# Row numbers copied four slots ahead, squares summed from two halves, and two slots' chains interleaved on VectorE

## The chip, the cores and the metric

The kernel runs on one core of a Trainium2 chip. The metric is the device time of one launch in microseconds (us). The kernel before took 510.49 us, the median of three runs (508.17, 510.49 and 514.8).

## What is computed

Two transformer layers over x of 4 x 512 tokens of width 128. Each layer adds a cross-attention to x and then a mixture of eight experts, of which every token takes two. The change touches the experts only:

```python
# layer 0: tokens x, expert e
h = gelu(x @ W1[e] + b1[e]);  y = h @ W2[e] + b2[e]
# layer 1
h = layernorm(relu(x @ W1[e] + b1[e])) * g1[e] + be1[e]
y = layernorm(relu(h @ W2[e] + b2[e])) * g2[e] + be2[e]
# both: out[t] = sum over the token's two experts of gate * y;  x = x + out
```

D is 128, the hidden width F is 512, and there are 8 experts.

## The kernel before, in words

There are 2048 tokens with two experts each, so 4096 rows. They are sorted by expert in HBM (the tensor `xslots`), each expert padded to a multiple of 128 rows, which gives at most 39 tiles of 128 rows. The program calls such a tile a slot (`NS` = 39). GpSimd scatters the rows into `xslots`; each row carries four more columns, the first of which is the number of the row of `yslots` to which its result must go. One layer's experts are a pipeline over the 39 slots, written out by hand as one instruction list per engine. Semaphores tie the lists together. Slot s takes these steps:

- SyncE (`load`, L423 to L428): waits until TensorE has transposed slot s-4 (`xst_done`) and until GpSimd has copied the row numbers of slot s-4 (`ret_ready`), then loads the 128 rows of slot s into one of four buffers `xs`. Behind it on the same queue `load_w1` (L418 to L421) loads W1 of the slot's expert, 256 KB, into one of four buffers.
- GpSimd (`copy_ids`, L545 to L549): copies the row numbers out of `xs` into one of four columns of `ret`. This waits for the load, and also for the scatter of slot s-4 to have landed (`returned`), because that scatter reads the same column of `ret`. In the list, `copy_ids` of slot s+2 stands ahead of `return_rows` of slot s.
- TensorE: transposes the rows (`turn_x`), makes the hidden tile with four matmuls (`hidden`) and the output with four more (`output`). Every fp32 matmul shows as two instructions in the trace. In layer 1 W2 has a 129th column of 1/F, so that column 128 of the output is the mean of h, and one more matmul with that column makes the mean of the squares from `hsum`. TensorE does turn(s+2), hidden(s+1), output(s) in this order.
- ScalarE: copies the transposed rows to SBUF (`turned_x`, L1025), applies Gelu or Relu with the bias in four instructions (`activate`, L1187). In layer 1 it also squares the hidden tile (`square_h`, L1194), takes the square root of the variance (`deviation_h`, L1198) and applies the second Relu (`activate_y`, L1202).
- VectorE: in layer 0 one instruction adds b2 (`finish`, L1729). In layer 1 it adds the squares 512 to 256 to 128 wide (`sum_h`, L1740 and L1741), reads mean and mean square (`variance_h`, L1733 and L1734), takes the reciprocal (L1745), scales and shifts the output (`shifted`, L1746), and for the second layer norm takes statistics and their sum (L1753, L1754) and scales into one of four buffers `ys` (`scaled`, L1755). In one pass the list does variance(s+1), sum(s+2), shifted(s+1), scaled(s). Every step that reads a result of VectorE itself waits for it on the spot (`chain`).
- GpSimd (`return_rows`, L537 to L541): waits for `ys`, and scatters the rows to `yslots` by the numbers in `ret`. `scaled` and `finish` wait for the scatter of slot s-4 before they write `ys` again.

Once in four slots each engine reads a packed table that tells the experts of the next four slots. After the last slot the results are fetched from `yslots` and added to x.

Of the kernel before, what the change touches and what calls it, by code (L numbers as in the profile page):

```python
# [19 lines left out]
P = 128  # L20
# [27 lines left out]
XBUF = 4  # L48
SUM0 = 32
# [81 lines left out]
def build(nc, d, out, xslots, yslots, sums_d, inv_d):  # L131
# [8 lines left out]
    with ctx:  # L140
# [179 lines left out]
        z_ready, relu_y_done = sem("z_ready"), sem("relu_y_done")  # L320
# [145 lines left out]
        def _(pool):  # L466
# [69 lines left out]
            def return_rows(k, s, j):  # L536

                m = r[k]
                n = j % XBUF
                wait_alone(pool, consts_ready, (m["y_ready"], s + 1), (m["ret_ready"], s + 1))  # L540
                gp.indirect_dma_start(out=yslots[:, :], out_offset=bass.IndirectOffsetOnAxis(ap=ret[:, n:n + 1], axis=0),  # L541
                                      in_=ys[:, n * RW:(n + 1) * RW], in_offset=None).then_inc(m["returned"][n], 16)

            def copy_ids(k, s, j):

                m = r[k]
                n = j % XBUF
                wait_alone(pool, consts_ready, (m["loaded"][n], uses(k, s, j) + 16), (m["returned"][n], uses(k, s, j)))
                gp.tensor_copy(ret[:, n:n + 1], xs[:, n * RW + D:][:, 0:1].bitcast(I32)).then_inc(m["ret_ready"], 1)  # L549

            def copy_and_return(k, s, j, left):

                if left > 2:
                    copy_ids(k, s + 2, j + 2)
                return_rows(k, s, j)

            for k in range(2):
                if k == 0:
                    for g in range(G):
# [5 lines left out]
                for s in range(2):  # L565
# [6 lines left out]
        def _(pe):  # L572
# [340 lines left out]
            def experts(k):  # L913
# [107 lines left out]
        def _(act):  # L1021
# [153 lines left out]
            def experts(k):  # L1175
# [24 lines left out]
                def activate_y(s, j):  # L1200
                    act.wait_ge(z_ready, s + 1)
                    sc_.activation(two(ya, j), two(ya, j), ACT.Relu).then_inc(relu_y_done, 1)  # L1202

                def tile(s, j, left, e, first=False):
# [12 lines left out]
                    if not first:  # L1217
                        activate_y(s - 1, j - 1)
# [14 lines left out]
                if k == 1:  # L1233
                    deviation_h(NS - 1)
                    activate_y(NS - 1, NS - 1)
# [55 lines left out]
        def _(dve):  # L1291
# [430 lines left out]
            def experts(k):  # L1722
# [8 lines left out]
                def variance_h(s, j):  # L1731
                    dve.wait_ge(m["y_done"], s + 1)
                    chain(v.tensor_copy(moments[:], ps[:, (4 + j % 2) * 512 + D:][:, 0:256].rearrange("p (a n) -> p a n", n=128)[:, :, 0]))  # L1733
# [3 lines left out]
                def sum_h(s, j):  # L1737
                    dve.wait_ge(squared, s + 1)
                    W(dve, m["y_done"], s - 1)
                    chain(v.tensor_tensor(halves, squares[:, 0:F // 2], squares[:, F // 2:F], ALU.add))  # L1740
                    v.tensor_tensor(two(hsum, j), halves[:, 0:P], halves[:, P:2 * P], ALU.add).then_inc(hsum_ready, 1)  # L1741

                def shifted(s, j, e):
                    dve.wait_ge(hsd_ready, s + 1)
                    chain(v.reciprocal(hrs[:, 2:3], hrs[:, 1:2]))  # L1745
# [3 lines left out]
                def scaled(s, j, e):  # L1749
                    o = ys[:, j % XBUF * RW:][:, 0:RW]  # L1750
                    W(dve, m["returned"][j % XBUF], uses(k, s, j))
                    dve.wait_ge(relu_y_done, s + 1)
                    chain(v.bn_stats(yst[:], two(ya, j)), consts_ready)  # L1753
                    chain(v.bn_aggr(o[:, D:D + 2], yst[:]))  # L1754
                    v.scalar_tensor_tensor(o[:, 0:D], two(ya, j), o[:, D:D + 1], at(g2_all, e, D),  # L1755
                                           ALU.subtract, ALU.mult).then_inc(m["y_ready"], 1)

                def tile(s, j, left, e):
# [7 lines left out]
                    if left > 1:  # L1766
                        shifted(s + 1, j + 1, e[1])
                    scaled(s, j, e[0])
# [3 lines left out]
                for s in range(NS):  # L1772
                    e = experts_by_slot(dve, s, packs)
                    if k == 1 and s == 0:
                        sum_h(0, 0)
                        variance_h(0, 0)
                        sum_h(1, 1)
                        shifted(0, 0, e[0])
# [130 lines left out]
```

## Time and profile before

| what | value |
|---|---|
| median of three runs | 510.49 us |
| the profiled execution, whole | 514.28 us |
| its span in the trace | 512.5 us |
| TensorE matmul busy | 404.1 us (79%) |
| VectorE busy | 288.3 us (56%) |
| ScalarE busy | 233.4 us (46%) |
| GpSimd busy | 166.7 us (33%) |
| layer 0's experts, from the first to the last L1729 | 182.9 to 265.3 us |
| layer 1's experts, from the first to the last L1755 | 377.6 to 491.7 us |

The profiled execution is the span plus 1.8 us around it. Busy shares are means over stages with different limits; the two expert stages are read by themselves.

### The profile page before, as it was taken

Reading aid. Unit: us, or ns where it says so; the run is one execution under the profiler, and the core shown is the slowest. Engines: PE = TensorE matmul, PEld = TensorE weight load, DVE = VectorE, ACT = ScalarE, POOL = GpSimd, SP = SyncE. Lnnn points to the kernel's source line nnn. Section 1 sums busy time; section 2 is a strip of 40 time slices with the busy share of each in tenths; the row PEclk is TensorE's granted clock in tenths of the full one; section 3 lists DMA queues with packets and bytes.
Section 4 is the critical chain, followed back from the end, with each engine's and each line's share of the span. In section 5 each row is a group of like instructions: output and inputs, shape, how many; then the busy total and the mean of one; then the engine's idle time right before and its main releaser. Section 6 shows DMA issues by size and latency. Waiting matters only on the chain. (4 is left out here: it accounts for less than half of the span.)

```text
span 512.5 us, 11176 instructions
## 1 busy us (share of the span) xinstructions
PE 404.1 (79%) x2727; PEld 290.8 (57%) x2743; DVE 288.3 (56%) x1228; ACT 233.4 (46%) x691; POOL 166.7 (33%) x285
## 2 busy tenths in 40 slices
PE   7896989999869599999996978784688877787710
PEld 3343334344658398888973555441477777787700
DVE  6962256766668711111116888766067756777646
ACT  2254334252312066556644323311288866888504
POOL 6100000032526335455550005556124344344320
PEclk9798999999879899999999788996899988999855
DMA  4736010102102456667626001113434544355236
GB/s 126 214 95 215 0 48 3 46 28 62 44 16 82 135 128 187 176 171 194 184 82 164 2 1 33 43 41 105 123 90 131 146 127 131 102 152 132 68 85 188
DMA packets 52886, 52.50 MB, mean 102 GB/s; under 512 B 7843, under 2 KB 38135, under 8 KB 52823
## 3 DMA queue, kind: packets, MB, share of 16 engines
q1 hardware_dynamic: 46056, 41.29, 30.4%
q0 software_dynamic: 4544, 9.61, 5.4%
q10 hardware_dynamic: 2223, 0.90, 0.7%
q8 instruction: 24, 0.39, 0.3%
q14 instruction: 39, 0.32, 0.2%
HBM read 38.68 MB, written 13.08 MB: 101 GB/s over the span
## 5 line engine op out<-in xcount | busy, mean ns | idle before, releaser
L541 POOL DMA_INDIRECT yslots<-v_heads,ret x78 | 80.1, 1027 | 99.9 <-issue 30.0
L1187 ACT ACTIVATE v_heads<-ps,vec_t 128x128 f32<-128x128 f32 x312 | 89.2, 368 | 42.2 <-PE ps L576 41.1
L576 PE MATMUL ps<-w,v_heads 128*128 (+1 forms) x702 | 95.7, 277 | 4.6 <-DVE v_heads L1741 2.6
L576 PEld LDWEIGHTS ps<-w,v_heads 128*128 128x128 f32 x702 | 88.8, 196 | 8.9 <-DVE v_heads L1741 6.0
L576 PE MATMUL ps<-xs_t,w 128*128 128x128 f32 x624 | 88.8, 288 | 0.0
L576 PEld LDWEIGHTS ps<-xs_t,w 128*128 128x128 f32 x624 | 81.3, 203 | 0.0
L533 POOL DMA_INDIRECT xslots<-rows,row_both x32 | 31.0, 968 | 125.3 <-DVE row_both L1584 94.4
L576 PE MATMUL ps<-pick,nothing 128*128 128x512 bf16 x205 | 54.7, 422 | 7.4 <-DVE packed_i L1618 6.7
L1729 DVE TENSOR_TENSOR v_heads<-ps,b_all 128x128 f32<-128x128 f32 x39 | 11.4, 292 | 77.4 <-PE ps L576 75.5
L579 PE MATMUL ps<-ident,xs 128*128 128x128 f32 x78 | 25.2, 323 | 33.8 <-DMA xs<-xslots 32.8
L533 POOL DMA_INDIRECT xslots<-v_heads,row_both x32 | 30.8, 961 | 61.6 <-DVE row_both L1584 44.1
L1395 DVE TENSOR_REDUCE neg_max<-ps 128x8 f32<-128x616 f32 x32 | 25.3, 798 | 33.8 <-PE ps L576 33.6
L1053 ACT ACTIVATE probs<-ps,mask_bias 103x1024 f32<-103x1024 f32 (+1 forms) x24 | 25.7, 1111 | 35.5 <-PE ps L576 35.5
L576 PEld LDWEIGHTS ps<-pick,nothing 128*128 128x128 bf16 x213 | 22.6, 109 | 33.2 <-issue 9.4
L1025 ACT ACTIVATE xs_t<-ps 128x128 f32<-128x128 f32 x78 | 21.8, 279 | 32.7 <-PE ps L579 32.5
L579 PEld LDWEIGHTS ps<-ident,xs 128*128 128x128 f32 x78 | 12.1, 156 | 40.4 <-DMA xs<-xslots 39.1
L576 PE MATMUL ps<-nothing 128*128 128x512 bf16 x89 | 28.6, 431 | 3.2 <-POOL nothing L469 1.4
L576 PE MATMUL ps<-k_heads,xn_both 32*128 32x308 f32 x128 | 24.7, 487 | 5.6 <-DVE neg_max L1395 4.5
L1025 ACT ACTIVATE k_heads<-ps 128x512 f32<-128x512 f32 (+4 forms) x21 | 12.9, 620 | 34.0 <-PE ps L579 18.2
L549 POOL COPY ret<-xs 128x1 int32<-128x1 int32 x78 | 15.1, 193 | 35.6 <-DMA yslots<-v_heads,ret 20.1
L576 PE MATMUL ps<-xn_both,k_heads 32*103 32x512 f32 (+1 forms) x96 | 24.4, 624 | 1.8 <-ACT probs L1053 1.8
L1740 DVE TENSOR_TENSOR v_heads<-v_heads 128x256 f32<-128x256 f32 x39 | 16.4, 421 | 16.6 <-ACT v_heads L1194 16.6
(292 smaller groups left out, 615.7 us busy)
## 6 DMA issues: line engine op xcount, KB each, us to landing
w<-in_L_ffn_W SPq DMA_DIRECT2D x78, 256.0 KB, 3.0
xs<-xslots SPq DMA_DIRECT2D x78, 66.0 KB, 1.9
k_heads<-yslots SPq DMA_DIRECT2D x8, 264.0 KB, 4.5
xn_both<-yslots SPq DMA_DIRECT2D x8, 256.0 KB, 4.9
yslots<-v_heads,ret POOLq DMA_INDIRECT x78, 3.3
x<-in_x SPq DMA_DIRECT2D x4, 256.0 KB, 4.8
out<-x SPq DMA_DIRECT2D x4, 256.0 KB, 2.3
inverses<-lanes SPq DMA_DIRECT2D x3, 256.0 KB, 3.2
```

The lines of the kernel that those rows point to most:

```text
L533: gp.indirect_dma_start(out=xslots[:, :], out_offset=bass.IndirectOffsetOnAxis(ap=idx[:, j:j + 1], axis=0), in_=row, in_offset=None).then_ ...
L541: gp.indirect_dma_start(out=yslots[:, :], out_offset=bass.IndirectOffsetOnAxis(ap=ret[:, n:n + 1], axis=0), in_=ys[:, n * RW:(n + 1) * RW] ...
L549: gp.tensor_copy(ret[:, n:n + 1], xs[:, n * RW + D:][:, 0:1].bitcast(I32)).then_inc(m["ret_ready"], 1)
L576: return te.matmul(o, a, b, start=start, stop=stop, **kw)
L579: return te.transpose(o, a, ident[0:rows, 0:rows])
L1025: ins = sc_.activation(o, i, ACT.Copy)
L1053: sc_.activation(two(probs, n, 4 * S)[0:w, half * 2 * S:(half + 1) * 2 * S], ps[0:w, half * 2 * S:(half + 1) * 2 * S], ACT.Exp, bias=mask_ ...
L1187: last = sc_.activation(two(hid, j, F)[:, c * P:(c + 1) * P], bank(j % 2, c * P, (c + 1) * P), ACT.Gelu if k == 0 else ACT.Relu, bias=b1_t ...
L1395: v.tensor_reduce(neg_max[:, u * 8:(u + 1) * 8].rearrange("p (b h) -> p b h", b=2), s4, AX.X, ALU.max, negate=True).then_inc(max_read, 1)
L1729: v.tensor_tensor(ys[:, n * RW:][:, 0:D], bank(4 + j % 2, 0, D), at(b2_all, e, D), ALU.add).then_inc(m["y_ready"], 1)
L1740: chain(v.tensor_tensor(halves, squares[:, 0:F // 2], squares[:, F // 2:F], ALU.add))
```

## The change

Three things are done.

1. `ret` gets 16 columns in place of 4. `copy_ids` no longer waits for a scatter to land, and it stands four slots ahead of `return_rows` in GpSimd's list in place of two.
2. In layer 1 VectorE no longer adds the squares down to 128 columns. It stops at 256, in one of two buffers `halves`, and TensorE adds the two halves with two matmuls into the same column of PSUM in place of one.
3. The second Relu moves from ScalarE to VectorE, and VectorE's list is rewritten so that behind each step whose result is needed stands a step of the other slot in flight; the wait for the result comes behind that step.

```diff
+IDS = 16
-        hsum = v_heads[:, 3 * F:3 * F + 2 * P]
-        halves = v_heads[:, 3 * F + 2 * P:4 * F]
+        halves = v_heads[:, 3 * F:4 * F]
-        ret = sb("ret", XBUF, I32)
+        ret = sb("ret", IDS, I32)
...
             def copy_ids(k, s, j):
-                n = j % XBUF
-                wait_alone(pool, consts_ready, (m["loaded"][n], uses(k, s, j) + 16), (m["returned"][n], uses(k, s, j)))
-                gp.tensor_copy(ret[:, n:n + 1], xs[:, n * RW + D:][:, 0:1].bitcast(I32)).then_inc(m["ret_ready"], 1)
+                n, i = j % XBUF, j % IDS
+                wait_alone(pool, consts_ready, (m["loaded"][n], uses(k, s, j) + 16))
+                gp.tensor_copy(ret[:, i:i + 1], xs[:, n * RW + D:][:, 0:1].bitcast(I32)).then_inc(m["ret_ready"], 1)
             def copy_and_return(k, s, j, left):
-                if left > 2:
-                    copy_ids(k, s + 2, j + 2)
+                if left > XBUF:
+                    copy_ids(k, s + XBUF, j + XBUF)
                 return_rows(k, s, j)
...
                     if k == 1:
                         pe.wait_ge(hsum_ready, s + 1)
-                        last = mm(bank(4 + j % 2, 256, 257), two(hsum, j), w2[1][:, D:D + 1])
+                        for c in range(2):
+                            last = mm(bank(4 + j % 2, 256, 257), two(halves, j, 2 * P)[:, c * P:(c + 1) * P], w2[1][:, D:D + 1],
+                                      start=(c == 0), stop=(c == 1))
...
-                def activate_y(s, j):
-                    act.wait_ge(z_ready, s + 1)
-                    sc_.activation(two(ya, j), two(ya, j), ACT.Relu).then_inc(relu_y_done, 1)
...
                 def sum_h(s, j):
-                    chain(v.tensor_tensor(halves, squares[:, 0:F // 2], squares[:, F // 2:F], ALU.add))
-                    v.tensor_tensor(two(hsum, j), halves[:, 0:P], halves[:, P:2 * P], ALU.add).then_inc(hsum_ready, 1)
+                    v.tensor_tensor(two(halves, j, 2 * P), squares[:, 0:F // 2], squares[:, F // 2:F], ALU.add).then_inc(hsum_ready, 1)
+                def relu_y(s, j):
+                    dve.wait_ge(z_ready, s + 1)
+                    return chain.start(v.tensor_scalar(two(ya, j), two(ya, j), 0.0, None, ALU.max))
+                def moments_y(s, j):
+                    W(dve, m["returned"][j % XBUF], uses(k, s, j))
+                    return chain.start(v.bn_aggr(ys[:, j % XBUF * RW:][:, D:D + 2], yst[:]))
...
                     if left > 1:
-                        variance_h(s + 1, j + 1)
+                        copied = moments_h(s + 1, j + 1)
+                    positive = relu_y(s, j)
+                    if left > 1:
+                        chain.until(copied)
+                        variance_h()
+                    chain.until(positive)
+                    counted = stats_y(j)
                     if left > 2:
                         sum_h(s + 2, j + 2)
+                    chain.until(counted)
+                    centred = moments_y(s, j)
                     if left > 1:
+                        inverted_h = inverse_h(s + 1)
+                    chain.until(centred)
+                    scaled(j, e[0])
+                    if left > 1:
+                        chain.until(inverted_h)
                         shifted(s + 1, j + 1, e[1])
-                    scaled(s, j, e[0])
```

VectorE's list in layer 1's experts, one pass of the loop, before. `moments`, `hrs` and `yst` are small results, `ps` is PSUM, and `v_heads` holds the squares, their sums, the output tile and `ys`.

```order
L1733 COPY moments<-ps 128x2
L1734 SCALAR_TENSOR_TENSOR hrs<-moments 128x1
L1740 TENSOR_TENSOR v_heads<-v_heads 128x256
L1741 TENSOR_TENSOR v_heads<-v_heads 128x128
L1745 RECIPROCAL hrs<-hrs 128x1
L1746 REGISTER_ALU x2
L1746 ISA
L1746 SCALAR_TENSOR_TENSOR v_heads<-ps,hrs,setup_buf 128x128
L1753 BN_STATS yst<-v_heads 128x6
L1754 BN_AGGR v_heads<-yst 128x2
L1755 ISA
L1755 SCALAR_TENSOR_TENSOR v_heads<-v_heads,setup_buf 128x128
```

The same pass of the changed kernel, in its own line numbers (L1749 is the Relu, L1760 scales the result, L1744 scales and shifts the output):

```order
L1728 COPY moments<-ps 128x2
L1749 TENSOR_SCALAR v_heads<-v_heads 128x128
L1731 SCALAR_TENSOR_TENSOR hrs<-moments 128x1
L1752 BN_STATS yst<-v_heads 128x6
L1737 TENSOR_TENSOR v_heads<-v_heads 128x256
L1756 BN_AGGR v_heads<-yst 128x2
L1741 RECIPROCAL hrs<-hrs 128x1
L1760 ISA
L1760 SCALAR_TENSOR_TENSOR v_heads<-v_heads,setup_buf 128x128
L1744 REGISTER_ALU x2
L1744 ISA
L1744 SCALAR_TENSOR_TENSOR v_heads<-ps,hrs,setup_buf 128x128
```

The nine compute instructions stay nine: the second add of squares is gone and the Relu is in. No instruction stands right behind the one whose result it reads, but for the Relu, which has only the copy between itself and the step that it reads.

TensorE's list around the end of one slot in layer 1 (`w_1` is here the name under which the second buffers are printed), before:

```order
L576 MATMUL ps<-w_1,v_heads 128x129
L576 ISA
L576 MATMUL ps<-w_1,v_heads 128x129
L576 MATMUL ps<-w_1,v_heads 128x1
L576 MATMUL ps<-xs_t,w_2 128x128 x4
```

and in the changed kernel:

```order
L576 MATMUL ps<-w_1,v_heads 128x129
L576 ISA
L576 MATMUL ps<-w_1,v_heads 128x129
L576 MATMUL ps<-w_1,v_heads 128x1 x2
L576 MATMUL ps<-xs_t,w_2 128x128 x4
```

The matmul for the mean square stands twice; nothing else moves on TensorE. GpSimd's list keeps the alternation of one copy (L549) and one scatter (L541), but five copies stand ahead of the first scatter of a layer where three stood.

## Rows read from the trace of the kernel before

**Rows 1.** Lines: L1729 of layer 0 and L1755 of layer 1, count, durations, first and last start.

```profile
L1729 DVE TENSOR_TENSOR v_heads<-ps,b_all x39: 291/292/293, 182.9 to 265.3; 128x128 f32<-128x128 f32 x39
...
L1755 DVE SCALAR_TENSOR_TENSOR v_heads<-v_heads,setup_buf x39: 350/352/354, 377.6 to 491.7; 128x128 f32<-128x128 f32 x39
```

**Rows 2.** Timeline, VectorE, a table read and one slot: start us, us, engine, line.

```profile
389.56 0.16 DVE L1733 COPY moments<-ps 128x2 f32<-128x2 f32 x1 [0.30 <-issue]
...
446.04 0.15 DVE L1733 COPY moments<-ps 128x2 f32<-128x2 f32 x1
...
446.36 0.42 DVE L1740 TENSOR_TENSOR v_heads<-v_heads 128x256 f32<-128x256 f32 x1
446.82 0.29 DVE L1741 TENSOR_TENSOR v_heads<-v_heads 128x128 f32<-128x128 f32 x1
447.03 0.15 DVE L1745 RECIPROCAL hrs<-hrs 128x1 f32<-128x1 f32 x1
447.49 0.35 DVE L1746 SCALAR_TENSOR_TENSOR v_heads<-ps,hrs,setup_buf 128x128 f32<-128x128 f32 x1 [0.31 <-DVE hrs L1745]
447.76 0.28 DVE L1753 BATCH_NORM_STATS2 yst<-v_heads 128x6 f32<-128x128 f32 x1
448.15 0.18 DVE L1754 BATCH_NORM_AGGREGATE v_heads<-yst 128x2 f32<-128x6 f32 x1
448.47 0.35 DVE L1755 SCALAR_TENSOR_TENSOR v_heads<-v_heads,setup_buf 128x128 f32<-128x128 f32 x1
448.74 0.15 DVE L1733 COPY moments<-ps 128x2 f32<-128x2 f32 x1
```

**Rows 3.** Waits, layer 1's experts (378 to 492 us): total us, times, longest.

```profile
SPq L91 <- POOL ret L549: 35.1, 27, 6.1
...
PE ps L579 <- DMA xs<-xslots: 18.7, 21, 3.0
...
PEld ps L576 <- DVE v_heads L1741: 5.5, 13, 1.0
```

**Rows 4.** Timeline, the longest stall of layer 1, GpSimd, SyncE and TensorE.

```profile
409.84 1.24 POOL L541 DMA_INDIRECT yslots<-v_heads,ret  x1 [3.94 <-DVE v_heads L1755]
...
412.08 0.33 SPq L428 DMA_DIRECT2D xs<-xslots  x1
...
413.97 0.47 PE L579 MATMUL ps<-ident,xs 128*128 128x128 f32 x1 [2.99 <-DMA xs<-xslots]
414.24 1.91 PE L576 MATMUL ps<-xs_t,w 128*128 128x128 f32 x8
```

**Rows 5.** Windows: us, busy of PE, PEld, DVE, ACT, POOL, granted clock, DMA share, GB/s.

```profile
414.00:416.00 2.00, 2.00 (x10) 2.00 (x11) 0.71 (x3) 0.46 (x2) 0.77 (x2) 0.50 0.88 202
```

**Rows 6.** Timeline, TensorE, the turn of one slot and of the next, layer 1.

```profile
403.69 0.33 PE L579 MATMUL ps<-ident,xs 128*128 128x128 f32 x1 [0.55 <-DMA xs<-xslots]
403.85 1.06 PE L576 MATMUL ps<-xs_t,w 128*128 128x128 f32 x8
...
405.86 0.30 PE L579 MATMUL ps<-ident,xs 128*128 128x128 f32 x1
```

**Rows 7.** Timeline, TensorE, the same pair in layer 0.

```profile
204.15 0.27 PE L579 MATMUL ps<-ident,xs 128*128 128x128 f32 x1
...
206.18 0.27 PE L579 MATMUL ps<-ident,xs 128*128 128x128 f32 x1
```

**Rows 8.** Timeline, ScalarE, one slot of layer 1.

```profile
445.91 0.26 ACT L1025 ACTIVATE xs_t<-ps 128x128 f32<-128x128 f32 x1
446.48 0.29 ACT L1198 ACTIVATE hrs<-hrs,eps 128x1 f32<-128x1 f32 x1 [0.31 <-DVE hrs L1734]
...
447.88 0.31 ACT L1202 ACTIVATE v_heads<-v_heads 128x128 f32<-128x128 f32 x1
448.09 0.61 ACT L1194 ACTIVATE v_heads<-v_heads 128x512 f32<-128x512 f32 x1
```

**Rows 9.** Waits, layer 0's experts (183 to 266 us), SyncE's queue.

```profile
SPq L91 <- POOL ret L549: 4.4, 5, 2.0
```

More of the change, by code:

```diff
@@ L564, in _ @@
                         place_rows(k, g)
-                for s in range(2):
+                for s in range(XBUF):
                     copy_ids(k, s, s)
@@ L1729, in finish, with moments_h, variance_h @@
                     v.tensor_tensor(ys[:, n * RW:][:, 0:D], bank(4 + j % 2, 0, D), at(b2_all, e, D), ALU.add).then_inc(m["y_ready"], 1)
-                def variance_h(s, j):
+                def moments_h(s, j):
                     dve.wait_ge(m["y_done"], s + 1)
-                    chain(v.tensor_copy(moments[:], ps[:, (4 + j % 2) * 512 + D:][:, 0:256].rearrange("p (a n) -> p a n", n=128)[:, :, 0]))
+                    return chain.start(v.tensor_copy(moments[:], ps[:, (4 + j % 2) * 512 + D:][:, 0:256].rearrange("p (a n) -> p a n", n=128)[:, :, 0]))
+                def variance_h():
                     v.scalar_tensor_tensor(hrs[:, 0:1], moments[:, 0:1], moments[:, 0:1], moments[:, 1:2],
@@ L1739, in sum_h, with inverse_h, stats_y, scaled @@
                     W(dve, m["y_done"], s - 1)
-                    chain(v.tensor_tensor(halves, squares[:, 0:F // 2], squares[:, F // 2:F], ALU.add))
-                    v.tensor_tensor(two(hsum, j), halves[:, 0:P], halves[:, P:2 * P], ALU.add).then_inc(hsum_ready, 1)
+                    v.tensor_tensor(two(halves, j, 2 * P), squares[:, 0:F // 2], squares[:, F // 2:F], ALU.add).then_inc(hsum_ready, 1)
+                def inverse_h(s):
+                    dve.wait_ge(hsd_ready, s + 1)
+                    return chain.start(v.reciprocal(hrs[:, 2:3], hrs[:, 1:2]))
                 def shifted(s, j, e):
-                    dve.wait_ge(hsd_ready, s + 1)
-                    chain(v.reciprocal(hrs[:, 2:3], hrs[:, 1:2]))
                     v.scalar_tensor_tensor(two(ya, j), bank(4 + j % 2, 0, D), hrs[:, 2:3], at(shift_all, e, D),
                                            ALU.mult, ALU.add).then_inc(z_ready, 1)
-                def scaled(s, j, e):
+                def relu_y(s, j):
+                    dve.wait_ge(z_ready, s + 1)
+                    return chain.start(v.tensor_scalar(two(ya, j), two(ya, j), 0.0, None, ALU.max))
+                def stats_y(j):
+                    return chain.start(v.bn_stats(yst[:], two(ya, j)))
+                def moments_y(s, j):
+                    W(dve, m["returned"][j % XBUF], uses(k, s, j))
+                    return chain.start(v.bn_aggr(ys[:, j % XBUF * RW:][:, D:D + 2], yst[:]))
+                def scaled(j, e):
                     o = ys[:, j % XBUF * RW:][:, 0:RW]
[L1751 to L1754, printed above, removed]
                     v.scalar_tensor_tensor(o[:, 0:D], two(ya, j), o[:, D:D + 1], at(g2_all, e, D),
                                            ALU.subtract, ALU.mult).then_inc(m["y_ready"], 1)
+                def first(s, j, e):
+                    copied = moments_h(s, j)
+                    chain.until(copied)
+                    variance_h()
+                    sum_h(s + 1, j + 1)
+                    inverted_h = inverse_h(s)
+                    chain.until(inverted_h)
+                    shifted(s, j, e)
                 def tile(s, j, left, e):
@@ L1775, in experts @@
                         sum_h(0, 0)
-                        variance_h(0, 0)
-                        sum_h(1, 1)
-                        shifted(0, 0, e[0])
+                        first(0, 0, e[0])
                     tile(s, s, NS - s, e)
```

12 lines of the change are left out of this document (6 added, 6 removed).

## The prediction

> **What bounds the kernel now.** I read the two expert stages apart from the rest, since the change touches nothing else. The first and last starts of one instruction that stands once in every slot give each stage's pace [rows 1]: layer 0 takes 265.3 - 182.9 = 82.4 us for 38 steps, 2.17 us a slot; layer 1 takes 491.7 - 377.6 = 114.1 us, 3.00 us a slot.
>
> Next comes a slot of layer 1 in which nothing waits for memory [rows 2]. VectorE comes back to the same instruction after 448.74 - 446.04 = 2.70 us, and the reader should look at where the start-to-start times differ from the durations. An instruction that reads nothing new starts some 0.08 us before the one ahead has ended (447.03 after 446.82, though that one lasts 0.29). One that reads the result of its neighbour starts later than its end: 0.31 us after the reciprocal, 0.11 after the statistics, 0.14 after their sum. So VectorE is serial at 2.70 us. Once in four slots it also reads the expert table and stands 0.30 us at the copy (389.56 in rows 2), 0.08 us a slot, so 2.78. That is the best pace of layer 1, and 38 x 2.78 = 105.6 us of the 114.1 are explained by it. The other 8.5 us are stalls.
>
> The stalls show in the waits of the stage [rows 3]: SyncE stood 35.1 us waiting for GpSimd's copy of row numbers, in 27 slots, and TensorE 18.7 us for rows of `xs`. One of them can be followed [rows 4]: a scatter starts late, at 409.84, the copy behind it is late, SyncE can issue the next load only at 412.08, and TensorE gets the rows at 413.97 after 2.99 us of idleness. Behind it the granted clock is 0.50, the 1.2 GHz level, for 2 us [rows 5], and the eight instructions of the hidden tile take 1.91 us [rows 4] where they took 1.06 [rows 6]. So one late row copy costs twice.
>
> TensorE's own pace is lower than either: 405.86 - 403.69 = 2.17 us in layer 1 with two instructions for the mean square [rows 6], and 206.18 - 204.15 = 2.03 in layer 0 without them [rows 7]. In layer 0 TensorE is thus the bound, with 82.4 - 38 x 2.03 = 5.3 us of stalls and table reads on top.
>
> **Part 1, the row numbers.** The copy of slot s needs only its load, and the scatter it used to wait for is 12 slots behind the one that last read its column. The wait of SyncE for GpSimd goes: a load is then held by the transpose four slots earlier alone, so that it can be issued more than three slots ahead of its use, some 7 us by the new pace, against landings of two to four. What is queued behind the copy on GpSimd is the scatter of a slot four back, whose data comes out of VectorE four slots after the load was issued; that wait is over before the scatter could start. Instructions: none added, five copies ahead of the first scatter in place of three, in a head that waits for TensorE anyway, cost nothing. Should that cover be absent, two copies are 0.4 us a layer at about 0.2 each, an estimate.
>
> In layer 1 nearly all of the 8.5 us of stalls hang on this chain. I keep 2.0 for late weights and the like: gain 6.5, bounds 0 and 8.5. In layer 0 SyncE waited for the copy for 4.4 us in all [rows 9], and TensorE's stalls are 5.3; gain 3.0, bounds 0 and 5.3. I take less than the whole since SyncE issues two loads a slot there and itself has little slack.
>
> **Part 2, the halves.** VectorE loses L1741, 0.21 us from its start to the next start [rows 2]. TensorE gets one more fp32 matmul of one column, two instructions, in every slot. The first such pair costs 2.17 - 2.03 = 0.14 us by the turns [rows 6, 7]; as two weight loads of 128 columns it can't be above two eighths of the hidden tile, 1.06/4 = 0.27 [rows 6]. I take 0.19, between the ends and nearer the lower, which is the same operation measured. TensorE's pace in layer 1 becomes 2.17 + 0.19 = 2.36 us.
>
> **Part 3, Relu and order.** ScalarE loses 0.21 us, from L1202 to L1194, and has now to wait for its own activation before the square, about 0.1 (estimate, from the waits on a neighbour in rows 2). From its square root to the end of the square it takes 448.09 + 0.61 - 446.48 = 2.22 us, plus 0.26 for the copy, 2.48 [rows 8]; less 0.21, plus 0.1, it is 2.37, and since the starts overlap by some 0.05 to 0.1, 2.3. VectorE gets the Relu, an operation that this stage doesn't show on it. The nearest row is L1741, the other 128x128 operation from SBUF to SBUF, at 0.29 us and 0.21 to the next start [rows 2], and I take 0.21; the bounds are 0.07 (what the covered reciprocal takes) and 0.60 (0.29 with the longest wait of rows 2, 0.31, behind it).
>
> With the waits covered, VectorE's pass shrinks from 2.70 by what rows 2 show between dependent neighbours, if each starts 0.08 before the end of the one ahead: 0.39 behind the reciprocal (0.46 to 0.07), 0.19 behind the statistics (0.39 to 0.20), 0.22 behind their sum (0.32 to 0.10), 0.12 behind L1740 (0.46 to 0.34). Less 0.21 for L1741 and plus 0.21 for the Relu, it is 1.78. The Relu reads what ended only one short instruction earlier, and the two scaling steps depend on small results; I add 0.25 for these. VectorE then needs 2.03 us, with the table 2.1, and falls from first to last of the three.
>
> The engines also hand each other work. From the mean square of slot s over copy and variance (0.6), square root (0.3), activation (1.2), square (0.65), sum (0.5) to the mean square of slot s+2 (0.65) it is 3.9 us by the durations of rows 2, 6 and 8, for two slots: no bound. So TensorE decides with 2.36; with the table reads and some loss from three engines so near each other I take 2.42.
>
> VectorE page of the Trainium skill, section The DRAIN you can't avoid: the rule says that one should minimise the number of operations and that leaving out semaphores gains nothing, since eight copies took the same time with and without. Here the count stays nine, so by the rule VectorE would stay near 2.7. The rows disagree in part: L1745 starts before L1741 has ended, while dependent steps lose 0.11 to 0.31 [rows 2]. I go by the rows, and the rule's result is the second rival.
>
> **The sum.** From the profiled execution of 514.3 us (512.5 of span and 1.8 around it): layer 1's pace 38 x (2.78 - 2.42) = 13.7; its stalls 6.5; layer 0's stalls 3.0; head and tail of the stages 0.5. Together 23.7, so 490.6. That execution is 3.8 us over the median of the three runs. The only thing that I see vary between executions is stalls, so the median run has fewer of them to lose: from 510.5 I take 13.7 + 0.5 and 9.5 - 3.8 = 5.7 of stalls, which gives 490.6 again. I predict 490.5.
>
> **The rivals.**
>
> First, the stalls stay. The copy was late because GpSimd's scatter was late [rows 4]; if the cause lies in the DMA rings themselves, loads are late without the copy too. For it speaks that TensorE waits for `xs` even in slots in which SyncE had issued at its usual time; against it that the wait was at most 3.0 us [rows 3], less than half of the new lead. Only the pace is gained: 510.5 - 13.7 = 496.8.
>
> Second, VectorE stays the bound at 2.70, because interleaving hides nothing. For it speaks the rule above, and that the two scaling steps still wait for registers; against it the overlaps in rows 2. Only the stalls go: 510.5 - 5.7 = 504.8.
>
> Third, the other side: TensorE loses its clock. In the new list the sum of squares stands behind the Relu, the variance and the statistics, and the matmul pair can't start before it. In the kernel before weights for it were waited for 13 times, 5.5 us in all, at most 1.0 [rows 3]. If the sum now comes later in every slot, TensorE idles in every slot and the clock is granted at 0.50 for long stretches, as after the stall [rows 5]. A slot at that level costs 0.85 more for the hidden tile and about as much for the output, 1.7 us (1.91 against 1.06 [rows 4, 6]). The gain of 20 us is eaten from 12 slots on, and with 20 of the 39 slots at half clock the time is 490.5 + 34 = 524.5. Against it: the sum loses one instruction, and the granted clock was 1.00 in nearly all slots that idled half a microsecond.
>
> That the change doesn't do what it says is no case here: the wait is gone from GpSimd's list, and the order of VectorE is fixed by hand.
>
> **Chances.** The forecast 0.76; stalls stay 0.11; VectorE stays the bound 0.08; half clock 0.05. The measurement tells about 2%, 10.2 us, from no change, so the line lies at 500.3. Faster by over 2%: 0.76, and 0.11 for the first rival, whose 496.8 lies on that side, 0.87. Within 2%: the second rival and a mild form of the third, 0.10. Slower: 0.03. The range: at the low end the extra matmul pair costs nothing more than 0.14, all stalls go (2.0 more and 2.3 more in layer 0) and the pace is 2.31: 490.5 - 4.2 - 4.3 = 482. At the high end the pair costs 0.27 and the handing over 0.1 more, 0.18 x 38 = 6.8, and layer 0 gives nothing, 3.0: 500.3. I give 482 to 500.
>
> **What would show it.** L1760 of the changed kernel should repeat every 2.4 us in layer 1, some 92 us for the 38 steps, and its layer 0 counterpart should take 79 in place of 82.4. SyncE's wait for GpSimd's copy should be gone, TensorE's wait for `xs` near nothing, and the granted clock of the stage 1.00 but for its ends. VectorE should show idle time with TensorE as its releaser. The forecast is wrong if VectorE's starts still lie 2.7 apart, if TensorE waits for L1737 in every slot, or if waits for `xs` of over a microsecond remain.

## The result and the profile after

The changed kernel takes 481.12 us, the median of ten runs (476.89 to 487.35), against 510.3 us for the kernel before in the same series (507.6 to 514.8). The ratio is 0.941, with a 95% interval of 0.937 to 0.945: faster by 29 us. Here and below, ratios and intervals leave out the executions that took over 1.5% more than the fastest one of their kernel, and medians in us leave none out. The forecast was 490.5 us with a range of 482 to 500. The direction and the kind of gain were right; the gain was forecast a third too small, and the time lies just under the range. The profiled execution took 482.7 us (span 481.0), 31.6 us less than the one of before.

The two lines whose first and last starts gave the pace of each stage [rows 1], now in the changed kernel:

```profile
L1724 DVE TENSOR_TENSOR v_heads<-ps,b_all x39: 291/292/293, 188.1 to 266.1; 128x128 f32<-128x128 f32 x39
...
L1760 DVE SCALAR_TENSOR_TENSOR v_heads<-v_heads,setup_buf x39: 350/352/393, 374.5 to 460.7; 128x128 f32<-128x128 f32 x39
```

Layer 0 took 78.0 us (82.4 before) and layer 1 86.2 us (114.1 before), which is 2.27 us a slot in place of 3.00. The two stages together give 4.4 + 27.9 = 32.3 us, 0.7 more than the 31.6 of the whole. The rest of the program makes up the difference: the changed kernel reaches the first of these lines 5.2 us later, before the change acts, and spends 4.4 us less between the stages and behind them.

TensorE in layer 1, timeline from the turn of one slot to the turn of the next, which answers to [rows 6]:

```profile
402.71 0.31 PE L579 MATMUL ps<-ident,xs 128*128 128x128 f32 x1
402.86 1.06 PE L576 MATMUL ps<-xs_t,w 128*128 128x128 f32 x8
403.75 1.40 PE L576 MATMUL ps<-w,v_heads 128*128 x12
405.01 0.31 PE L579 MATMUL ps<-ident,xs 128*128 128x128 f32 x1
```

The turn returns after 405.01 - 402.71 = 2.30 us. No bracket names idle time, and the matmul groups overlap at their ends. Of the 35 intervals between turns in the steady part, 34 lie between 2.29 and 2.35 us and one is 2.41, where before they ran from 2.1 to 5.4. The window of the stage says the same (us, then busy of PE, PEld, DVE, ACT, POOL, granted clock, DMA share, GB/s):

```profile
378.00:460.00 82.00, 80.44 (x731) 79.58 (x729) 66.35 (x321) 73.91 (x241) 41.73 (x69) 1.00 0.57 155
```

TensorE's weight loads are busy for 79.6 of 82 us, and the granted clock is 1.00 throughout, the 2.4 GHz level; the dips that followed the stalls [rows 5] are gone. VectorE is idle for 16 us.

VectorE, timeline of one pass, against [rows 2]:

```profile
403.15 0.16 DVE L1728 COPY moments<-ps 128x2 f32<-128x2 f32 x1 [0.31 <-PE ps L576]
403.22 0.22 DVE L1749 TENSOR_SCALAR v_heads<-v_heads 128x128 f32<-128x128 f32 x1
403.36 0.22 DVE L1731 SCALAR_TENSOR_TENSOR hrs<-moments 128x1 f32<-128x1 f32 x1
403.49 0.29 DVE L1752 BATCH_NORM_STATS2 yst<-v_heads 128x6 f32<-128x128 f32 x1
403.74 0.42 DVE L1737 TENSOR_TENSOR v_heads<-v_heads 128x256 f32<-128x256 f32 x1
404.08 0.17 DVE L1756 BATCH_NORM_AGGREGATE v_heads<-yst 128x2 f32<-128x6 f32 x1
404.17 0.13 DVE L1741 RECIPROCAL hrs<-hrs 128x1 f32<-128x1 f32 x1
404.39 0.35 DVE L1760 SCALAR_TENSOR_TENSOR v_heads<-v_heads,setup_buf 128x128 f32<-128x128 f32 x1
404.71 0.35 DVE L1744 SCALAR_TENSOR_TENSOR v_heads<-ps,hrs,setup_buf 128x128 f32<-128x128 f32 x1
405.18 0.16 DVE L1728 COPY moments<-ps 128x2 f32<-128x2 f32 x1
```

This pass takes 2.03 us (403.15 to 405.18), the figure that the prediction worked out for VectorE. It isn't VectorE's own pace, though: the copy at 405.18 reads what TensorE finishes at 403.75 + 1.40 = 405.15, so the pass still contains a wait for TensorE that no bracket names. What the nine instructions take by themselves is shown further down, 1.77 us. Seven of the nine starts after the first lie before the end of the instruction ahead. The Relu takes 0.14 us from its start to the next (403.22 to 403.36); 0.21 had been taken.

The waits of the stage (378 to 460 us), the three longest of the engines and then SyncE's, against [rows 3]:

```profile
POOL yslots L541 <- DVE v_heads L1760: 38.7, 32, 3.4
DVE v_heads L1737 <- ACT v_heads L1196: 5.2, 23, 0.4
DVE moments L1728 <- PE ps L576: 3.3, 13, 0.4
```

```profile
SPq L92 <- PE ps L576: 5.8, 15, 0.6
SPq L92 <- POOL ret L549: 2.1, 1, 2.1
```

TensorE's waits for `xs` are gone from the list (18.7 us before), and SyncE's wait for GpSimd's copies is down to 2.1 us, once, against 35.1. In its place SyncE waits 5.8 us for TensorE's matmuls (L576): a load of W1 also waits until the hidden tile of four slots earlier is made. That GpSimd waits 38.7 us for VectorE is idle time of an engine with nothing to do.

### The profile page after: what moved, and what is told of

It is laid out like the page before. It is cut to its first block, busy times and chain, and to the rows that moved or that the text cites. A ratio compares the mean times of both kernels' runs of the same rounds, so it can differ in the third digit from the quotient of the medians.

```text
span 481.0 us, 11254 instructions
## 1 busy us (share of the span) xinstructions
PE 396.1 (82%) x2805; PEld 290.6 (60%) x2821; DVE 277.8 (58%) x1228; ACT 225.7 (47%) x652; POOL 162.9 (34%) x285
## 4 chain that ended last, share of the span: by engine, by line
PE 31%; DVE 20%; issue 14%; ACT 12%; DMA 9%; POOL 6%; SPq 4%; ACTq 2%; DVEq 0%; POOLq 0%
PE ps L576 29%; ACT v_heads L1189 6%; POOL xslots L533 4%; DMA xs<-xslots 3%; DVE neg_max L1390 2%; PE ps L579 2%; ACTq L1189 1%; ACT xs_t L1027 1%; SPq L427 1%; DMA xn_both<-yslots 1%; DVE statg L1436 1%; DVE stats L1309 1%; DVE rows L1454 1%; ACT hrs L1200 1%; ACT k_heads L1281 1%
## 5 line engine op out<-in xcount | busy, mean ns | idle before, releaser
L541 POOL DMA_INDIRECT yslots<-v_heads,ret x78 | 76.4, 979 | 73.3 <-DVE v_heads L1760 45.7
L576 PE MATMUL ps<-w,v_heads 128*128 (+1 forms) x780 | 97.8, 268 | 1.4 <-ACT v_heads L1189 1.4
L576 PEld LDWEIGHTS ps<-w,v_heads 128*128 128x128 f32 x780 | 93.6, 192 | 2.8 <-issue 2.1
L576 PE MATMUL ps<-xs_t,w 128*128 128x128 f32 x624 | 86.2, 283 | 0.0
L576 PEld LDWEIGHTS ps<-xs_t,w 128*128 128x128 f32 x624 | 79.7, 199 | 0.0
L576 PE MATMUL ps<-pick,nothing 128*128 128x512 bf16 x205 | 50.1, 396 | 7.1 <-DVE packed_i L1613 6.7
L1390 DVE TENSOR_REDUCE neg_max<-ps 128x8 f32<-128x616 f32 x32 | 25.3, 798 | 38.9 <-PE ps L576 38.7
L576 PEld LDWEIGHTS ps<-pick,nothing 128*128 128x128 bf16 x213 | 21.4, 103 | 30.2 <-DVE packed_i L1613 6.8
L579 PE MATMUL ps<-ident,xs 128*128 128x128 f32 x78 | 23.8, 306 | 11.5 <-DMA xs<-xslots 11.2
L576 PE MATMUL ps<-k_heads,xn_both 32*128 32x308 f32 x128 | 26.0, 497 | 7.4 <-DVE neg_max L1390 6.4
L576 PE MATMUL ps<-nothing 128*128 128x512 bf16 x89 | 29.4, 441 | 3.2 <-POOL nothing L469 1.4
L576 PE MATMUL ps<-xn_both,k_heads 32*103 32x512 f32 (+1 forms) x96 | 25.1, 644 | 1.8 <-ACT probs L1055 1.8
L549 POOL COPY ret<-xs 128x1 int32<-128x1 int32 x78 | 14.9, 191 | 31.6 <-DMA xs<-xslots 31.0
L1196 ACT ACTIVATE v_heads<-v_heads 128x512 f32<-128x512 f32 x39 | 24.6, 631 | 1.2
```

The costliest lines, as they stand in the source:

```text
L549: gp.tensor_copy(ret[:, i:i + 1], xs[:, n * RW + D:][:, 0:1].bitcast(I32)).then_inc(m["ret_ready"], 1)
L576: return te.matmul(o, a, b, start=start, stop=stop, **kw)
L579: return te.transpose(o, a, ident[0:rows, 0:rows])
L1196: sc_.activation(squares[:], two(hid, j, F), ACT.Square).then_inc(squared, 1)
L1390: v.tensor_reduce(neg_max[:, u * 8:(u + 1) * 8].rearrange("p (b h) -> p b h", b=2), s4, AX.X, ALU.max, negate=True).then_inc(max_read, 1)
```

## The experiments

Eleven further kernels and, once more, the changed one were run, in four series, each beside the kernel before on the same chip. Ratios are to that kernel and compare across the series. Stage times come from one profiled execution of each kernel. The paces are those of the profiled execution, from the first to the last of the line that scales the result, over 38 steps.

### Part 1 alone, and all but part 1

```diff
 # part 1 alone: the kernel before with
-                wait_alone(pool, consts_ready, (m["loaded"][n], ...), (m["returned"][n], ...))
+                wait_alone(pool, consts_ready, (m["loaded"][n], ...))
-                if left > 2:
-                    copy_ids(k, s + 2, j + 2)
+                if left > XBUF:
+                    copy_ids(k, s + XBUF, j + XBUF)
```

> The kernel before with part 1 alone (16 columns, no wait for the scatter, copies four ahead). Theory: VectorE's serial pass stays, so layer 1 goes at 2.78 us a slot (105.6 us from first to last L1755) without stalls, layer 0 at 2.05 (78 us), total about 498 to 501. Rival, the row numbers set the pace itself: layer 1 falls to 2.3 us a slot and the total to 481 to 485 without parts 2 and 3.

Measured: 502.7 us, ratio 0.988 (0.980 to 0.996). Layer 0 took 77.8 us, layer 1 106.7 us, 2.81 a slot, with starts 2.70, 2.70, 2.78 and 3.09 apart in a pattern of four that hardly varies. So the theory holds: without the stalls VectorE's serial pass is what remains, at 2.81 rather than 2.78; the total lies 1.7 us over the range expected. SyncE's queue in layer 1 (378 to 478 us) held a surprise:

```profile
SPq L92 <- POOL ret L550: 23.3, 25, 3.2
```

It still waits for the copy in 25 slots, yet TensorE never waits for `xs`. The wait didn't vanish, it lost its consequence: the copy stands behind a scatter that waits for VectorE, but for one four slots back.

```diff
 # all but part 1: the changed kernel with the old copy_ids, 4 columns, copies two ahead
```

> The changed kernel with part 1 undone (4 columns, wait for the scatter, copies two ahead), parts 2 and 3 kept. Theory: the pace of TensorE, 2.30 us, is reached between stalls, but the waits of SyncE for the copy stay or grow, so layer 1 takes 95 to 100 us in place of 86 and layer 0 82 in place of 78; total 492 to 498. Rival, parts 2 and 3 did all of it: 481 to 485, with no waits for xs.

Measured: 495.6 us, ratio 0.962 (0.954 to 0.970). The profiled execution took 499.0 us, so its stage times lie on the long side: layer 1 took 95.0 us and layer 0 85.8; turns of 2.30 to 2.33 us stand between others of up to 3.4; SyncE waited for the copy for 21.2 us in layer 1. Part 1 alone gives 1.2%, the others alone 3.8%, together 5.9%. That is 0.9 more than the sum, but each figure is uncertain by 0.4 to 0.8, so it isn't shown that the parts support each other. What is shown is that both are needed for the whole gain.

### Which half of part 1 it is

```diff
 # the changed kernel, 16 columns and no wait for the scatter, but
-                if left > XBUF:
-                    copy_ids(k, s + XBUF, j + XBUF)
+                if left > 2:
+                    copy_ids(k, s + 2, j + 2)
```

> The changed kernel with the copies two slots ahead as before, but with 16 columns and without the wait for the scatter. Theory (the wait for the landed scatter did the harm): like the changed kernel, 480 to 483, no waits of TensorE for xs. Rival (the distance of four slots is needed, since a copy stands behind a scatter that waits for VectorE): layer 1 90 to 95 us, total 485 to 492, TensorE waits for xs.

Measured: 490.8 us, ratio 0.962 (0.955 to 0.969), the same as with all of part 1 undone; layer 1 93.7 us. My theory fell and the rival holds: taking away the wait for the landed scatter gives nothing that can be measured in the total, and the distance gives the 2.1% between this run and the changed kernel. A stall of layer 1 in this run, timeline of GpSimd, SyncE and TensorE:

```profile
405.26 0.99 POOL L541 DMA_INDIRECT yslots<-v_heads,ret  x1 [3.59 <-DVE v_heads L1760]
406.25 0.19 POOL L549 COPY ret<-xs 128x1 int32<-128x1 int32 x1
...
407.25 0.33 SPq L428 DMA_DIRECT2D xs<-xslots  x1
...
409.15 0.33 PE L579 MATMUL ps<-ident,xs 128*128 128x128 f32 x1 [1.89 <-DMA xs<-xslots]
```

The scatter waits for VectorE, the copy stands behind the scatter, the load needs the copy, and TensorE needs the load 1.9 us later. No landed scatter is in this chain. Layer 0 tells it differently. There GpSimd's copies waited for landed scatters for 18.0 us in the kernel before and for 19.5 us in the run with all of part 1 undone, and the stage took 82.4 and 85.8 us. Here, with the wait gone and the distance still two, it took 78.5 us, about what it takes with the whole of part 1 (78.0), and SyncE waited for the copy for 0.4 us in place of 4.4 and 7.3. So by these single profiles layer 0's few us come from the removed wait and layer 1's from the distance. With 4 columns the distance of four isn't to be had, though: the copy would have to wait for a scatter that stands behind it in the same list. That is what the 16 columns are for.

### The order of VectorE's list

```diff
 # the changed kernel, the same nine instructions of a pass, each wait on the spot:
+                        chain.until(moments_h(s + 1, j + 1))
                         variance_h()
...
                         sum_h(s + 2, j + 2)
...
+                        chain.until(inverse_h(s + 1))
+                        shifted(s + 1, j + 1, e[1])
+                    chain.until(relu_y(s, j))
+                    chain.until(stats_y(j))
+                    chain.until(moments_y(s, j))
                     scaled(j, e[0])
```

> The changed kernel, the same nine instructions of VectorE in a pass, but in the order of before with each wait on the spot. Theory (interleaving hides the waits between neighbours): a pass takes 2.70 - 0.33 + 0.22 + about 0.15 = 2.7 us, VectorE is the bound again, total 481 + 38 x 0.4 = 496 to 499. Rival (the rule that leaving out waits gains nothing, only the count of operations matters): within 1% of the changed kernel, 479 to 485.

Measured: 504.7 us, ratio 0.988 (0.979 to 0.996); layer 1 107.5 us, 2.83 a slot. The theory holds in kind: VectorE is the bound again. Its pass of 2.7 was 0.1 too short, since most passes take 2.79 to 2.88 and one in four, with the table read, 3.07; the total lies 5.7 us over the range expected. VectorE, timeline of most of a pass:

```profile
421.66 0.16 DVE L1741 RECIPROCAL hrs<-hrs 128x1 f32<-128x1 f32 x1
422.14 0.35 DVE L1744 SCALAR_TENSOR_TENSOR v_heads<-ps,hrs,setup_buf 128x128 f32<-128x128 f32 x1 [0.32 <-DVE hrs L1741]
422.40 0.32 DVE L1749 TENSOR_SCALAR v_heads<-v_heads 128x128 f32<-128x128 f32 x1
422.76 0.29 DVE L1752 BATCH_NORM_STATS2 yst<-v_heads 128x6 f32<-128x128 f32 x1
423.09 0.18 DVE L1756 BATCH_NORM_AGGREGATE v_heads<-yst 128x2 f32<-128x6 f32 x1
423.49 0.35 DVE L1760 SCALAR_TENSOR_TENSOR v_heads<-v_heads,setup_buf 128x128 f32<-128x128 f32 x1 [0.22 <-DVE v_heads L1756]
```

The starts stand 0.48, 0.26, 0.36, 0.33 and 0.40 apart. From L1752 to L1756 it is 0.33 here and from L1756 to L1760 0.40, where the interleaved list lets another instruction fill the same time. Two kernels with the same nine VectorE instructions a pass differ by 4.7% for the order alone. The Trainium skill, VectorE: DVE Perf Modes, section Rules for kernel authors, says for chained operations to mind the count and not the semaphores; the second rival of the prediction went by that. This run decides against it for short operations that depend on each other: with the same count a pass of the serial list takes 2.69 us at the shortest, and one of the interleaved list 1.77.

```diff
 # parts 1 and 2 without part 3: the kernel of "part 1 alone" with
-                    chain(v.tensor_tensor(halves, squares[:, 0:F // 2], squares[:, F // 2:F], ALU.add))
-                    v.tensor_tensor(two(hsum, j), halves[:, 0:P], halves[:, P:2 * P], ALU.add).then_inc(hsum_ready, 1)
+                    v.tensor_tensor(two(halves, j, 2 * P), squares[:, 0:F // 2], squares[:, F // 2:F], ALU.add).then_inc(hsum_ready, 1)
```

> Parts 1 and 2 without part 3: the kernel before with the row numbers and the halves of the changed one, Relu on ScalarE, VectorE's old order. Theory (VectorE serial at 2.81 us a slot in the run with part 1 alone): a pass loses L1741 and its wait, 0.33 us, so 2.48 a slot and a total of 502.7 - 38 x 0.33 = 490 to 492. Rival (another hand-over, not VectorE's length, holds the old order at 2.8, as it holds the serial order with Relu on VectorE at 2.83): 500 to 504.

Measured: 493.2 us, ratio 0.965 (0.956 to 0.973); layer 1 98.1 us, the passes 2.48 to 2.49 apart with 2.9 to 3.1 once in four. The total lies 1.2 us over the range expected. One dependent add on the serial VectorE costs 0.21 us in an ordinary slot (2.70 to 2.49, 2.78 to 2.57) and 0.23 as a mean of the stage, not the 0.33 expected: the reciprocal still starts 0.44 us behind the wide add, where 0.34 had been taken. In this old order part 2 is worth 2.3% (0.988 to 0.965). Part 3 on top of it is worth another 2.4% (0.965 to 0.941); that is less than the 4.7% above, since there the serial list carries the Relu as well.

### The other two edits taken back one at a time

```diff
 # the adds back on VectorE, the second behind the statistics' sum, one matmul pair on TensorE
+                        last = mm(bank(4 + j % 2, 256, 257), two(hsum, j), w2[1][:, D:D + 1])
...
                     centred = moments_y(s, j)
+                    if left > 2:
+                        fold_h(j + 2, added)
```

> The changed kernel with both adds of the squares on VectorE and one matmul pair on TensorE; the second add stands behind the statistics' sum. Theory (TensorE bounds layer 1 at 2.30 us, VectorE has slack): TensorE's turn falls to 2.17 us and the total to 476 to 480. Rival (VectorE has no such slack; part 2 was needed): its pass grows by 0.21 to 0.35 us over 2.3, the total is 488 to 494.

Measured: 480.5 us, ratio 0.940 (0.933 to 0.946), the same as the changed kernel, and layer 1 took 87.7 us. Neither account holds, though the total lies only just over the theory's range. TensorE's turns come down to 2.13 in one slot of four, and the result line L1763 repeats after 2.33, 2.08, 2.34 and 2.65, 2.31 as a mean. VectorE's ten instructions aren't what holds it there: a pass in which nothing is late takes 1.93 us (from 414.21). The shortest turn of TensorE is 2.13 and the shortest slot of ScalarE 2.07, TensorE stands still for a table read 8 times (3.0 us in all), and the others wait behind it. That the three have too little slack to absorb these reads fits, but no run tests it. With part 1 and the new order in place, part 2 gives nothing that can be told, and the intervals leave room for about 1% either way.

```diff
 # the Relu back on ScalarE behind its activation; VectorE's statistics wait for it
+                    if not first:
+                        activate_y(s - 1, j - 1)
...
-                def stats_y(j):
+                def stats_y(s, j):
+                    dve.wait_ge(relu_y_done, s + 1)
```

> The changed kernel with the Relu back on ScalarE; VectorE's new order stays and waits for it before the statistics. Theory (ScalarE's floor is 2.2 us without the Relu and TensorE's 2.30 bounds): ScalarE comes to 2.35 to 2.45 and bounds slightly, total 482 to 487. Rival (the Relu's place is without effect, the order is all): 479 to 482. Second rival (the Relu waits behind ScalarE's long activation and holds VectorE): 2.7 us a slot, 495 and over.

Measured: 482.6 us, ratio 0.947 (0.936 to 0.959); layer 1 87.4 us, turns of TensorE 2.30 with single ones of 2.4 to 2.6. By the intervals it can't be told from the changed kernel, though this one is wide and leaves room for 2%; the profiled stage is 1.2 us longer. So the move of the Relu shows no gain either, and what part 3 gives is, as far as these runs tell, its order.

### What TensorE's instructions cost

```diff
 # two more matmuls: the pair is made twice, with the same result
-                        for c in range(2):
+                        for c in (0, 1, 0, 1):
```

> The changed kernel with the two matmuls for the mean square made twice (the second time from the start, same result): four more instructions of TensorE a slot. Theory (TensorE bounds layer 1): 0.27 to 0.30 us a slot more, 2.58, total 491 to 493. Rival (it is not the bound, or one-column matmuls are free): 481 to 484.

Measured: 498.2 us, ratio 0.977 (0.970 to 0.985). TensorE's timeline, turn to turn:

```profile
401.81 0.31 PE L579 MATMUL ps<-ident,xs 128*128 128x128 f32 x1
401.96 1.06 PE L576 MATMUL ps<-xs_t,w 128*128 128x128 f32 x8
402.85 1.84 PE L576 MATMUL ps<-w,v_heads 128*128 x16
404.56 0.31 PE L579 MATMUL ps<-ident,xs 128*128 128x128 f32 x1
```

404.56 - 401.81 = 2.75 us, and every one of the steady turns is 2.74 or 2.75. TensorE is the bound, but at another price than I had: four instructions cost 0.44 us, 0.11 each, and the 21 instructions of a turn (1 for the transpose, 8 for the hidden tile, 8 and 4 for the output) in 2.30 us are 0.11 each as well. The estimate of 0.27 to 0.30 for four came from the same wrong step as the prediction's.

```diff
 # one matmul, over the first half alone; the other half's squares are left out of the variance
+                        last = mm(bank(4 + j % 2, 256, 257), two(halves, j, 2 * P)[:, 0:P], w2[1][:, D:D + 1])
```

> The changed kernel with one matmul for the mean square, over the first of the two halves; the squares of the other half are left out of the variance, VectorE's work is unchanged. Theory (TensorE takes 0.11 us an instruction, as 17, 21 and 25 of them in 1.9, 2.30 and 2.74 us show): the turn falls to 2.08 us and the total by 8 us, to 472 to 475. Rival (ScalarE, whose four steps start 2.18 us apart in a slot when nothing waits, or VectorE takes over): 2.18 to 2.25 us, 476 to 479. Second rival (TensorE's pace in layer 1 isn't set by its count of instructions): 2.30, 480 to 482.

Measured: 477.0 us, ratio 0.932 (0.925 to 0.939). The shortest turns are 2.07 to 2.09, which are 19 instructions at 0.11, as the theory had it; but the mean of the stage is 2.21, and the result line repeats after 2.13, 1.98, about 2.7 with the table read, and 2.15. So the rival holds for the total. Which engine takes over shows only in part. It isn't VectorE, whose list is unchanged; here is a pass of it in which nothing is late:

```profile
411.15 0.16 DVE L1726 COPY moments<-ps 128x2 f32<-128x2 f32 x1 [0.30 <-issue]
411.23 0.22 DVE L1747 TENSOR_SCALAR v_heads<-v_heads 128x128 f32<-128x128 f32 x1
...
412.65 0.35 DVE L1742 SCALAR_TENSOR_TENSOR v_heads<-ps,hrs,setup_buf 128x128 f32<-128x128 f32 x1
412.92 0.15 DVE L1726 COPY moments<-ps 128x2 f32<-128x2 f32 x1
```

412.92 - 411.15 = 1.77 us for the nine instructions. In the stage (374 to 458 us) VectorE waits 5.1 us for ScalarE's squares, in 17 slots, ScalarE 3.2 us for TensorE, in 8, and TensorE stands still for a table read 8 times, 3.0 us in all. The shortest slot of ScalarE is 2.07, like TensorE's. So the next gain seems to need both of these; no run tests that.

### What holds layer 0

```diff
 # layer 0's weight loads from the fifth slot on leave SyncE's list, with its table reads, and stand behind
 # activate(s + 1) on ScalarE; the run after it has % 2 in place of % 1
+                        if left > XBUF and (s + XBUF) % 1 == 0:
+                            act.dma_start(w1[j % XBUF][:], ...
```

> The changed kernel, with the weight loads of layer 0 from the fifth slot on issued by ScalarE in place of SyncE. Theory (layer 0 at 2.05 us a slot is held by SyncE, which issues two loads every 1.89 us and never waits, while 17 instructions of TensorE at 0.11 need 1.87): layer 0 falls from 78 to 72 to 75 us, total 2 to 5 us under the changed kernel. Rival (TensorE bounds layer 0 at 2.03): layer 0 stays at 78. Second rival: ScalarE, which stands between TensorE's two steps, loses the 0.5 us that an issue takes and layer 0 grows to 85 and over.

> As the run before, but ScalarE issues only the even slots' weights of layer 0. Theory (SyncE bounds layer 0): 72 to 75 us for layer 0, at least as good as with all of them moved. Rival (TensorE): 78. Second rival (ScalarE): between 78 and the run before.

> The changed kernel unaltered, on the same chip as the two runs before, as their base: 480 to 483 us, layer 0 78 us, layer 1 86 us, turns of TensorE 2.30 apart.

The three ran on one chip. All weights moved: 479.5 us, ratio 0.941 (0.936 to 0.945). Every second one: 480.0 us, 0.939 (0.933 to 0.945). The changed kernel again: 482.2 us, 0.943 (0.937 to 0.948). The first and last start of layer 0's line, first with all weights moved, then of the changed kernel on that chip:

```profile
L1739 DVE TENSOR_TENSOR v_heads<-ps,b_all x39: 291/292/293, 183.1 to 258.7; 128x128 f32<-128x128 f32 x39
```

```profile
L1724 DVE TENSOR_TENSOR v_heads<-ps,b_all x39: 291/292/294, 183.5 to 263.2; 128x128 f32<-128x128 f32 x39
```

75.6 us against 79.7, with TensorE's shortest turns at 1.89 in both. Every second one moved gave 76.7. Neither reached the 72 to 75 expected. In the profile with all of them moved SyncE waits 25.0 us for TensorE in layer 0, where in the changed kernel it waits 3.1 us, and no wait of TensorE for `xs` is left, where in the changed kernel there are 6, of 3.4 us in all. That agrees with SyncE as what TensorE waits for in layer 0, but the totals overlap in their intervals, so a gain is not shown. In the nine profiles of kernels with all of part 1 and SyncE's old list, the stage took 76.7 to 79.8 us; with all weights moved it is below all of them, by 1.1 us from the nearest.

## Why the prediction was right, and where it wasn't

**What bounded the kernel before.** Right. The run with part 1 alone shows both halves of the reading: the stalls go and a pass of VectorE at 2.81 us stays (2.78 was worked out from one slot and a table read of 0.30; a slot with the read takes 0.39 more than one without). For layer 0 the reading "TensorE is thus the bound" didn't hold; see part 2 below.

**Part 1.** Its terms were 6.5 us in layer 1 and 3.0 in layer 0; the run with part 1 alone had 114.1 - 106.7 = 7.4 and 82.4 - 77.8 = 4.6 in the profiled executions. The statement "the wait of SyncE for GpSimd goes" holds in the changed kernel (35.1 us to 2.1). With part 1 alone it fails, though not in its effect: the wait stays in 25 slots, 23.3 us, while VectorE is slow. The run with two slots' distance showed that the wait taken away, which the prediction put first, is worth nothing in layer 1 by itself; there the distance does it.

**Part 3, VectorE.** Right in the mechanism: subtracting what dependent neighbours lost gave 1.78 us, and the pass in which nothing is late takes 1.77. That it fits to the last digit is luck, since the Relu took 0.13 to 0.14 in place of the 0.21 in the sum and other steps took more. The 0.25 added on top wasn't there; the 2.03 us of the changed kernel's pass is a wait for TensorE that happens to give the same figure. The serial order measured the mechanism from the other side. The second rival, VectorE stays the bound, fell with it.

**Part 2 and TensorE's pace.** This is the step that failed: "TensorE's pace in layer 1 becomes 2.17 + 0.19 = 2.36 us", and then 2.42 "with the table reads and some loss". The pair costs 0.22 to 0.23, so 0.19 was near. The base was wrong. I took 2.17 and 2.03 as TensorE's own pace in the two layers, from turns without a long wait in front. By 0.11 an instruction they are 19 x 0.11 = 2.09 and 17 x 0.11 = 1.87, and the shortest turns with these counts are 2.07 and 1.89. The trace of the kernel before had this price in the very turn that was read; TensorE in layer 0, timeline around [rows 7]:

```profile
204.25 1.06 PE L576 MATMUL ps<-xs_t,w 128*128 128x128 f32 x8
205.19 1.15 PE L576 MATMUL ps<-w,v_heads 128*128 x8
...
206.29 0.28 PE L576 MATMUL ps<-xs_t,w 128*128 128x128 f32 x1
```

One instruction lasts 0.28 us and eight of them 1.06, so their starts lie (1.06 - 0.28)/7 = 0.11 apart. The 0.16 by which the turn exceeds 17 of these is a pause around 205.19, between the hidden tile and the output, too short for a bracket. So both turns contained pauses that were priced as work. Who caused the pauses of these two turns isn't shown. Over the stages TensorE was fed by VectorE in layer 1 (with part 1 alone its weight loads wait 19.0 us for VectorE's sums, 28 times), and in layer 0 most likely by SyncE. The true pace is 2.30; 38 x 0.12 = 4.6 us of the error, of which 0.06 a slot is the base and the pair and 0.06 the allowance for loss between engines, which was for nothing: the turns are regular to 0.06 us, but for one.

**The rest of the error.** The 2.0 us kept for stalls in layer 1 weren't there. The last two steps of the stage take 1.61 us each, since TensorE has left by then, which the sum of 38 equal steps overlooks: 1.4 us, of which slightly longer steps elsewhere took back 0.3, so 1.1. Layer 0 gave 4.4 in place of 3.0. Together 4.6 + 2.0 + 1.1 + 1.4 = 9.1. Against that, the 0.5 for heads and tails wasn't there and the rest of the program took 0.8 us more. That makes 490.6 - 9.1 + 1.3 = 482.8 for the profiled execution; it took 482.7. The median of the ten runs is 1.6 us lower again, and no trace shows from what.

**The range.** Its low end took the pace down to 2.31 and all stalls away, and landed at 482. It missed by 0.9 us, since it allowed no better pace than that with everything else at its best, and nothing for the end of the stage.

**The other rivals.** That the stalls stay: no, no wait for `xs` is left. That TensorE loses its clock: no, it is granted at 1.00 for the stage, and no wait of TensorE for the sum of squares stands among the stage's listed waits.

## What to carry to other kernels

Price an engine's pace by the distance between the starts of neighbouring instructions in a stretch where it is truly full, or by a run that adds some; a turn or a pass with no bracket may still contain a wait for a neighbour, as both TensorE's 2.17 and VectorE's 2.03 did. Where a small copy gates a load, look at what stands ahead of the copy in its list: distance in the list can be worth more than the removal of a wait. Short dependent steps on VectorE are worth interleaving with those of another tile, and a stage bound by one engine should be checked for what the next one needs before work is moved there: here the halves on TensorE, worth 2.3% in the old order, and the Relu on VectorE showed no gain once the order was right.

## What was not expected of the hardware

TensorE took 0.11 us for each instruction of an fp32 matmul with 128 weight columns at a granted clock of 1.00, whether it streamed 128 columns or one: 19 in 2.07 us, 21 in 2.30 and 25 in 2.74, where the four or two that come and go stream one column. In this stream a one-column fp32 matmul was as dear as a full one.

A 128x128 fp32 maximum with a constant, from SBUF to SBUF, took 0.22 us on VectorE in the interleaved list (median of 39), while an add of two such tiles took 0.29 [rows 2]; started right behind the operation whose result it reads, the same maximum showed 0.32 (median of 39 in the serial list).
